# Pairwise products of 64 features: which units load early, and when the result's groups are stored

**Trace summary.** One profiled execution on the slowest core, in us unless ns is written; L12 is line 12 of the kernel. 1 busy time (PEld: TensorE's weight loads), 2 busy tenths in 40 slices (PEclk: granted clock), 3 DMA queues, 4 the chain that ended last, 5 costly groups with the idle time before them and its releaser, 6 DMA issues. The chain is left out here.

```text
span 222.3 us, 22904 instructions
## 1 busy us (share of the span) xinstructions
PE 190.1 (86%) x10528; PEld 180.6 (81%) x10528; DVE 127.6 (57%) x157; ACT 136.3 (61%) x271; POOL 127.9 (58%) x519
## 2 busy tenths in 40 slices
PE   5737999699899999999899979998969989699910
PEld 4736899598799998999799979997969979599910
DVE  6002366643846676666567674949292674748483
ACT  0533477464777777777677757776646757477542
POOL 1000007685093858585856767494919169897972
PEclk9995899969999999999999999999996999999985
DMA  5992899999999999999999999999999999999145
GB/s 220 422 417 86 299 416 426 420 425 417 407 426 423 422 425 425 423 417 425 424 422 417 406 422 369 385 399 425 422 426 377 357 424 390 415 424 409 38 197 190
DMA packets 11966, 83.78 MB, mean 377 GB/s; under 512 B 1328, under 2 KB 1712, under 8 KB 3760
## 3 DMA queue, kind: packets, MB, share of 16 engines
q1 hardware_dynamic: 10656, 75.16, 82.6%
q10 hardware_dynamic: 1296, 8.47, 9.5%
HBM read 67.11 MB, written 16.52 MB: 376 GB/s over the span
## 5 line engine op out<-in xcount | busy, mean ns | idle before, releaser
L281 ACT COPY xt_sb<-xt_ps 128x512 f32<-128x512 f32 x256 | 131.5, 601 | 71.5 <-PE xt_ps L236 69.3
L163 POOL COPY rows<-square 128x78 f32<-128x78 f32 (+32 forms) x509 | 119.8, 294 | 89.9 <-DVE square L321 89.2
L253 PE MATMUL gram_ps<-xt_sb 128*32 128x64 f32 (+1 forms) x8448 | 114.4, 213 | 6.2 <-issue 4.0
L315 DVE COPY gram_sb<-gram_ps 128x384 f32<-128x384 f32 x128 | 68.7, 551 | 87.5 <-PE gram_ps L253 83.4
L253 PEld LDWEIGHTS gram_ps<-xt_sb 128*32 128x32 f32 x8448 | 106.5, 114 | 11.2 <-issue 6.7
L236 PE MATMUL xt_ps<-ident,x_sb 64*128 64x64 f32 x2080 | 82.1, 230 | 15.8 <-DMA x_sb<-x 13.1
L236 PEld LDWEIGHTS xt_ps<-ident,x_sb 64*128 64x128 f32 x2080 | 74.1, 143 | 20.2 <-issue 16.6
L321 DVE STREAM_TRANSPOSE square<-gram_sb 128x3072 f32<-128x3072 f32 (+2 forms) x17 | 54.1, 3188 | 1.7
L177 POOL COPY x_sb<-spare 128x2048 f32<-128x2048 f32 x4 | 7.5, 1895 | 0.0
L163 ACT COPY rows<-square 128x32 f32<-128x32 f32 (+13 forms) x14 | 3.6, 259 | 5.1 <-issue 4.7
L306 DVE MEMSET xt_sb<- 128x1024 f32 x4 | 3.6, 912 | 1.5 <-PEq L355 1.0
## 6 DMA issues: line engine op xcount, KB each, us to landing
x_sb<-x SPq DMA_DIRECT2D x60, 1024.0 KB, 9.8
out<-rows ACTq DMA_DIRECT2D x8, 1008.0 KB, 9.7
out<-rows SPq DMA_DIRECT2D x7, 1008.0 KB, 17.4
spare<-x SPq DMA_DIRECT2D x4, 1024.0 KB, 10.1
out<-rows SPq DMA_DIRECT2D x1, 370.5 KB, 2.4
out<-rows SPq DMA_DIRECT2D x1, 248.0 KB, 2.0
out<-rows ACTq DMA_DIRECT2D x1, 207.0 KB, 2.1
out<-rows SPq DMA_DIRECT2D x1, 182.5 KB, 2.8
```

The source lines that it names most:

```text
L163: copy(dst, src).then_inc(done, 1)
L253: last = nc.tensor.matmul(products(n)[q * BLK:(q + 1) * BLK, j0:j0 + F - i0, m], xt_sb[:, k % XTS, c + i0:c + i0 + HF], xt_sb[:, k % XTS, ...
L281: nc.scalar.copy(dst[:, n, half, :, :, :], src).then_inc(moved, 1)
L315: nc.vector.tensor_copy(gram_sb[:, g, :, k * MP:(k + 1) * MP], products(k)).then_inc(evicted, 1)
```

**Old kernel.**

| what | value |
|---|---|
| time, median of 3 runs (lowest, highest) | 225.31 us (223.98, 226.92) |
| the profiled execution's own time | 224.12 us |
| its span in the profile | 222.3 us |
| TensorE busy (matmuls) | 190.1 us, 86% |
| VectorE, ScalarE, GpSimd busy | 57%, 61%, 58% |
| DMA | 83.78 MB, mean 377 GB/s over the span |
| HBM read, written | 67.11 MB, 16.52 MB |

**Computes.**

```python
r_x = jax.random.normal(key, (2048, 64, 128), jnp.float32)   # scaled and shifted a little

def reference(x):
    IU, JU = np.triu_indices(64, k=1)
    gram = jnp.einsum('bfd,bgd->bfg', x, x)
    return gram[:, IU, JU]                                   # (2048, 2016)
```

**Modification.** The four units that are loaded early into spare are now 35, 43, 51 and 59; their loads are issued at the same places in SyncE's order as before. GpSimd copies each ahead of packing groups 7, 9, 11 and 13. Units 60 to 63 are loaded in order like the others. ScalarE now issues the stores of groups 0 to 12, the one of group m behind its copies of group m + 2; SyncE issues those of 13 and 14 behind its loads.

```diff
     RS = 8
-    STORE_AT = (2, 4, 6, 8, 10, 11, 12, 13)
+    STORE_AT = (2, 3, 4, 5, 6, 7, 8, 9, 10, 11, 12, 13, 14)
     MORE_AT = ()
...
-    LATE = range(60, 64)
+    LATE = (35, 43, 51, 59)
     LATE_AT = (6, 6, 8, 10)
-    COPIES = {13: (60, 61), 14: (62, 63)}
+    COPIES = {7: (35,), 9: (43,), 11: (51,), 13: (59,)}
```

**Estimate beforehand.** The DMA engines were taken as the bound: loads ending at about 194 us plus 10 us for four stores and up to 1 us more, then about 15.7 us; a gain of about 2 us of 225.3 gave 223.0 us, between 218.5 and 226.5.

**Outcome.** Change in run time: +2.7%.

The kernel takes 230.51 us (median of four runs, 229.72 to 231.8) against 225.24 us before (also of four): the ratio is 1.0268, with a 95% interval from 1.0219 to 1.0317. It is slower. The profiled execution took 230.31 us, with a span of 228.5 us.

A forecast was written before the change was run, and what follows sets the result against it.

The forecast's parts named there:

- The DMA bounds the kernel where the change acts.: From 40 to 200 us the DMA share is 0.98 to 1.02 at roughly 410 GB/s, and TensorE waits for loads.
- Two of the waits: TensorE's load waits: about 1.1 us once per pair of groups, and 1.3 to 2.1 us per store from 155 us on.
- A store moved ahead takes about 2.5 us.: In the load stream, four added stores of about 1.03 MB each delay its end by 10 us at 0.41 MB/us.
- The failed step: At the end of the loads, unit 63 lands at 204 to 205 us; its transposes begin some 2 us before 206.57.
- What follows unit 63 stays about 15.7 us.: After unit 63's transposes begin, last eviction, swap, packing and small stores stay about 15.7 us, hiding stores 13 and 14.
- The way to the slower side: From group 3 on, TensorE waits about 2 us per store and its clock falls: 228 us; slower by over 2%: 0.10.

**Why the prediction was wrong.**

The forecast was 223.0 us, a gain of about 2 us; the change took 230.51 us against 225.24, a loss of 5.3 us. The main cause of the slowdown is that three stores of about 1 MB each were moved into a stretch where loads already filled the DMA. The loads come in 64 units of 1 MB, which TensorE transposes and multiplies in order. With the whole change unit 34 began at 124.19 us instead of 117.34, 6.85 us late, and the span grew by 6.2 us. With only those three stores, behind groups 3, 5 and 7, taken back to the end, unit 34 began at 117.58 us and the kernel took 223.15 us instead of 230.51.

- **The DMA bounds the kernel where the change acts.** This was right for the first half: from 40 to 125 us its share was 1.01 before and after, at 421 and 417 GB/s. For the second half it was wrong: after the change the DMA moved 383 GB/s from 125 to 198 us, at a share of 0.96, and 293 GB/s from 200 to 210 us, with loads still to come. Two of the waits were also misread: from 155 us on they were 1.07 to 2.08 us rather than 1.3 to 2.1 (the one at 182.46 us was 1.07), and the one at 85.82 us was 0.40 rather than about 1.1; the sum does not use them.
- **A store moved ahead takes about 2.5 us.** Right for the three stores, a little low for two: counted from unit 15, which is ahead of the first added store, the change took 7.4 us longer to unit 34, 2.5 us for each store; two stores added to the old kernel cost 5.8 us, 2.9 us each. With the right half of the three stores left out, the delay was 3.9 us instead of 7.4, so it is the bytes that count. The Trainium skill, in "DMA: Bandwidth & Descriptors", section "Issuing engines are not separate DMA queues", says that transfers started by different engines run on the same 16 DMA engines and interleave. The trace agrees: over the whole kernel the bytes on ScalarE's queue rose from 8.47 to 13.63 MB, and the full rate, from 40 to 125 us, stayed what it was, 421 and 417 GB/s.
- **The failed step: the added stores only push the end of the load stream from 194 us to 204 or 205 us, and unit 63 starts there.** This treated the loads as one stream that keeps the DMA full to its end, and took the four units that TensorE ran from the spare buffers before as time that would be saved. But a load is issued only when TensorE has transposed the unit four before it, which held its buffer, so each delay of TensorE also delays later loads. The 6.85 us arose at once, nearly all of it in waits of 1.2 to 2.0 us up to 124 us. TensorE did not catch up: without waits and at full clock it takes about 2.75 us a unit (13.7 us for the five from 58 to 63 before), whether the unit came early or just now. Unit 58 began at 197.90 us instead of 192.86, and the five units to 63 took 15.2 us against 13.7, without any wait for a load. Unit 63 was thus set by TensorE's own pace, at 213.06 us, more than 8 us after the forecast. SyncE could issue its load only after unit 59 had been transposed, at about 203.3 us, when by the forecast it had nearly landed; it landed 8.6 us later, at about 212 us (before, the last load of the stream landed at about 195 us). That the buffers hold the loads back is read from the kernel's waits and this trace; no run had more buffers.
- **What follows unit 63 stays about 15.7 us.** Right: 228.5 - 213.06 = 15.4 us. For this reason nothing came back: the DMA was already idle for part of that time before (a share of 0.57 from 198 to 222 us, and of 0.37 from unit 63 on), so emptying it of stores shortened nothing.
- **The way to the slower side, 228 us by a wait of about 2 us at each store and by falls of the clock.** Its first half happened: waits for loads rose from 13.1 us in 10 to 22.7 us in 15. It was given too little weight. The clock was not the cause: after 40 us it fell twice before (Gram products of 2.74 us at 44.70 us and 2.49 us at 167.27 us) and only once after the change, by the Gram products of 2.71 us at 199 us, which added some 1.5 us before unit 63.
- **The moved early units (35, 43, 51 and 59 in place of 60 to 63).** They were not what costs. With them alone the kernel took 223.64 us, 0.9945 of before; with the thirteen stores alone it took 236.07 us, so beside those they save 5.6 us. From unit 34 to unit 63 they alone save 4.6 us, and the two further stores there, behind groups 9 and 14, cost about 4.3 us. So the second half came out even, at 88.9 us against 89.2, and the loss of the first half remained.

**What to carry to other kernels.**

In these runs a store put in where loads filled the DMA, with TensorE just behind them, cost the time of its bytes at once. By this account it is won back only where the end of the kernel waits for stores, which it did not before; no run here showed it. Read the DMA share of both stretches before moving a transfer: the one it comes from had room here (0.57), the one it went to had none (1.01). Loads that wait for a buffer do not form a stream that can be summed by bytes: ask for each late load which unit frees its buffer, and when.

**What the runs showed of the hardware that was not expected.**

After a wait of 2.0 us for a load at 197.90 us the granted clock fell from its full level, 2.4 GHz, to 1.2 GHz for a while (0.50 from 200 to 202 us, 0.87 on average from 200 to 210 us), and a unit's Gram products took 2.71 us instead of 1.60. Waits as long (1.94 us at 98 and at 111 us, 1.98 us at 124 us) brought no such fall; from 40 to 125 us the clock stayed at 1.00. What makes the difference was not tried.
